# Layer 1's weights split and its expert rows filled during layer 0, later waits, four output buffers

## The diff under test

Layer 0's program gets two more kinds of work. A stage W loads four weight chunks of layer 1 in each of rounds 0 to 2, splits them on ScalarE (hi) and VectorE (lo), and stores the halves in DRAM. Each of 16 rounds also writes a sixteenth of `d_sorted` (2,176 rows of 1,028 bytes) with pad rows. Between the layers only constants are loaded and folded; h2's halves are loaded and awaited before TensorE's first round, the attention weights and biases are loaded in round -3 and awaited at their first use, and the rows of ones move to round -2. The experts write no pads and have four token and output buffers.

```diff
-L_OF = {"P": 1, "M": 0, "T": -1, "X": -2}
+L_OF = {"P": 1, "M": 0, "T": -1, "X": -2, "W": 0}
+PREP_ROUNDS, PREP_PER_ROUND = 3, 4
@@ def layer0_order():
         if c == 0:
-            order += [("P", "x_ld", 0), ("T", "xr_ld", 0)]
+            order += [("P", "x_ld", 0), ("T", "xr_ld", 0), ("P", "pad", 0)]
+        order += [("W", "prep_ld", c // 2)] if c % 2 == 0 else [("W", "prep", c // 2), ("W", "prep_st", c // 2)]
@@ def layer0_sequences, sync
+                    if stage == "W":
+                        if not isinstance(base, int):
+                            continue
+                        n = PREP_PER_ROUND * add + i
+                        src, dst, _, _, _, width = chunk(n)
+                        if n == PREP_PER_ROUND and kind == "prep_ld":
+                            for d, plain in table_parts:
+                                sp.dma_start(d, plain).then_inc(S["table_out"], 16)
+                        if kind == "prep_ld":
+                            sp.wait_ge(S["prep_lo"], n)
+                            sp.dma_start(prep_raw[:, 0:width], src).then_inc(S["prep_in"], 16)
+                        elif kind == "prep_st":
+                            sp.wait_ge(S["prep_lo"], n + 1)
+                            sp.dma_start(dst, prep[:, :, 0:width].bitcast(F32)).then_inc(S["prep_out"], 16)
+                    elif kind == "pad":
+                        sp.dma_start(seq(pad_rows, stage), pad[:, :, :].to_broadcast([P, CAP // SEQ, PAY])).then_inc(S["pad_out"], 16)
...
+            sp.wait_ge(S["pad_set"], 2)
+            sp.dma_start(d_sorted[EXPERTS * CAP:, :].rearrange("(n p) w -> p n w", p=P),
+                         pad[:, :, :].to_broadcast([P, TILES, PAY])).then_inc(S["pad_out"], 16)
             run(sp, rounds)
@@ scalar
+                    if kind == "prep" and isinstance(base, int):
+                        n = PREP_PER_ROUND * add + i
+                        _, _, x, hi, _, _ = chunk(n)
+                        act.wait_ge(S["prep_in"], 16 * (n + 1))
+                        act.wait_ge(S["prep_out"], 16 * n)
+                        nc.scalar.copy(hi, x).then_inc(S["prep_hi"], 1)
@@ vector
+                    if kind == "prep" and isinstance(base, int):
+                        n = PREP_PER_ROUND * add + i
+                        _, _, x, hi, lo, _ = chunk(n)
+                        dve.wait_ge(S["prep_hi"], n + 1)
+                        nc.vector.tensor_tensor(lo, x, hi.bitcast(F32), ALU.subtract).then_inc(S["prep_lo"], 1)
@@ def attention, sync
-            sp.wait_ge(S["ones_set"], 1)
-            for j in range(HPG):
-                for t in range(TILES):
-                    sp.dma_start(ck[SPLIT_ROWS:P:32, j, cut(t)].bitcast(F32), ones_row[0:ROWG, :]).then_inc(S["ones_in"], 16)
+            def rest_of_weights():
+                for part, dst in enumerate((w_hi, w_lo)):
+                    sp.dma_start(dst[:, 0:B_GZ * P].bitcast(F32), d_b[:, part, :]).then_inc(b_loaded, 16)
...
+            def rows_of_ones():
...
             def rounds(base, add, now):
+                if isinstance(base, int) and add == -3:
+                    rest_of_weights()
+                if isinstance(base, int) and add == -2:
+                    rows_of_ones()
@@ tensor; ScalarE and VectorE wait in the same way
                         if kind == "mqk":
+                            if not looped:
+                                pe.wait_ge(b_loaded, 16 * (2 + ROWG * HPG))
...
+            pe.wait_ge(f_loaded, 32)
             run(pe, rounds)
@@ def experts
-        XB, WB = 5, 4
+        XB, WB, OB = 5, 4, 4
...
-            sp.wait_ge(S["tails_i"], 1)
-            for e in range(EXPERTS):
-                v = sp.value_load(tails_i[0:1, e:e + 1], min_val=e * CAP, max_val=e * CAP + BATCH * SEQ)
-                sp.dma_start(rows_at(v), pad[:, :, :]).then_inc(S["pad_out"], 16)
             sp.wait_ge(S["plan_i"], 1)
             def load_rows(k):
                 v = sp.value_load(plan_i[0:1, 1, k:k + 1], min_val=0, max_val=EXPERTS * CAP)
-                if k == 0:
-                    sp.wait_ge(S["pad_out"], 16 * (EXPERTS + 1))
...
-                if k >= 2:
-                    dve.wait_ge(S[f"out_out{k % 2}"], 16 * TILES * (k // 2))
-                nc.vector.tensor_copy(token[:, k % 2, :], xt[k % XB][:, :, 2 * P]).then_inc(S["token"], 1)
+                if k >= OB:
+                    dve.wait_ge(S[f"out_out{k % OB}"], 16 * TILES * (k // OB))
+                nc.vector.tensor_copy(token[:, k % OB, :], xt[k % XB][:, :, 2 * P]).then_inc(S["token"], 1)
@@ def layer1, the block of constants
-                at = B_AT["bq"]
-                for g in range(ROWG):
-                    for j in range(HPG):
-                        sp.dma_start(qk_bias[32 * g + j:32 * g + 32:HPG, :],
-                                     d_cols[32 * g + DH1 * j:32 * g + DH1 * j + DH1, at:at + 2]).then_inc(ins_done, 16)
-                sp.wait_ge(ins_done, (6 + ROWG * HPG) * 16)
+                for dst, src in ((f_w3[:, :], HANDED["plain"][:, A_W3 * P:]), (w3_row[:, :], HANDED["rows"][:, 2, :]),
+                                 (f_scale[:, :], HANDED["cols"][:, A_AT["h2s"]:A_AT["h2s"] + HID])):
+                    sp.dma_start(dst, src).then_inc(w3_in, 16)
+                for part, dst in enumerate((f_hi, f_lo)):
+                    sp.dma_start(dst[:, :].bitcast(F32), d_f[:, part, :]).then_inc(f_loaded, 16)
+                sp.wait_ge(ins_done, 6 * 16)
+                sp.wait_ge(w3_in, 48)
...
-        prepare_weights(nc, "b", d_split, w_hi, w_lo,
-                        [(0, B_MQ, None), (B_MQ, 2, None), (B_MV, 1, None)], by_dim=(B_MQ,))
-
-        expert_table(nc, d_split, d_plain, d_cols, d_b2, d_table)
```

More of the change, by code:

```diff
@@ L159, in layer0_sequences @@
 def layer0_sequences(nc, psum, w_hi, w_lo, w_plain, col, bias, half_bias, decay, rows, ident, s1_half, s12_half, minus_half, eps,
-                     d_x, d_x1, d_g1):
+                     d_x, d_x1, d_g1, d_sorted, prep_chunks, table_parts):
     with ExitStack() as ctx:
@@ L214, in layer0_sequences @@
         ga = sb("ga", [P, HID, SEQ])
+        pad = sb("pad", [P, 1, PAY])
+        prep_raw = sb("prep_raw", [P, HID * P])
+        prep = sb("prep", [P, 2, HID * P], F32R)
         TOK, RING = 7, (0, 1, 2, 3, 4, 5, 6)
@@ L224, in bank @@
             return psum[:, bank_of[u], :]
-        sems("x_in", "xr_in", "x1_out", "g1_out")
+        sems("x_in", "xr_in", "x1_out", "g1_out", "pad_set", "pad_out", "prep_in", "prep_hi", "prep_lo", "prep_out", "table_out")
         sems("P_filled", "M_filled", "T_filled", "wo_done")
@@ L243, in live, with chunk @@
         def live(r):
-            return [step for step in order if 0 <= r + L_OF[step[0]] < BATCH]
+            return [step for step in order if 0 <= r + L_OF[step[0]] < (PREP_ROUNDS if step[0] == "W" else BATCH)]
+        def chunk(n):
+            src, dst, by_dim = prep_chunks[n]
+            width = src.shape[1]
+            x = prep_raw[:, 0:width]
+            hi, lo = prep[:, 0, 0:width], prep[:, 1, 0:width]
+            if by_dim:
+                x = x.rearrange("p (g j d) -> p g d j", j=4, d=8)
+                hi, lo = (h.rearrange("p (g d j) -> p g d j", d=8, j=4) for h in (hi, lo))
+            return src, dst, x, hi, lo, width
         x_rows = d_x.rearrange("a (t p) d -> a p t d", p=P)
         x1_rows = d_x1.rearrange("a (t p) d -> a p t d", p=P)
+        pad_rows = d_sorted[0:EXPERTS * CAP, :].rearrange("(a n p) w -> a p n w", p=P, a=BATCH)
         block = ctx.enter_context(nc.Block())
@@ L285, in _ @@
             sp.wait_ge(S["g1_out"], 32 * BATCH)
+            sp.wait_ge(S["pad_out"], 16 * (BATCH + 1))
+            sp.wait_ge(S["prep_out"], 16 * len(prep_chunks))
+            sp.wait_ge(S["table_out"], 16 * len(table_parts))
         @block.tensor
@@ L444, in _ @@
         def _(dve):
+            nc.vector.memset(pad[:, :, :], 0.0).then_inc(S["pad_set"], 1)
+            dve.wait_ge(S["pad_set"], 1)
+            nc.vector.memset(pad[:, :, 2 * P:PAY], float(BATCH * SEQ)).then_inc(S["pad_set"], 1)
             def rounds(base, add, now):
@@ L597, in layer0, with layer0_program @@
 def layer0(nc, d_x, d_split, d_plain, d_cols, d_rows, d_ident, d_x1):
-    d_g1 = nc.dram_tensor("g1_scratch", (2, BATCH, P, HID, SEQ), F32, kind="Internal").ap()
-    HANDED.update(split=d_split, plain=d_plain, cols=d_cols, rows=d_rows, g1=d_g1)
+    HANDED.update(x=d_x, split=d_split, plain=d_plain, cols=d_cols, rows=d_rows, ident=d_ident, x1=d_x1)
+def layer0_program(nc, d_x, d_split, d_plain, d_cols, d_rows, d_ident, d_x1, d_g1, d_sorted, prep_chunks, table_parts):
     with ExitStack() as ctx:
@@ L680, in layer0 @@
         layer0_sequences(nc, psum, w_hi, w_lo, w_plain, col, bias, half_bias, decay, rows, ident, s1_half, s12_half, minus_half, eps,
-                         d_x, d_x1, d_g1)
+                         d_x, d_x1, d_g1, d_sorted, prep_chunks, table_parts)
 GH, GDK, GDV = 4, 32, 64
@@ L833, in attention @@
```

(149 more changed lines are left out.)

6 lines of the change are left out of this document (3 added, 3 removed).

## What the kernel has to compute

```python
x = L0_attn_x
xn = _layernorm(x)
x = x + _L0_attn_ref(xn, ...) + _L0_ffn_ref(xn, ...)     # layer 0
xn = _layernorm(x)
x = x + _L1_attn_ref(xn, ...) + _L1_ffn_ref(xn, ...)     # layer 1

# _L0_attn_ref: state = decay * state + k_t * v_t over 512 steps, 16 heads of 64; projection; gelu feed-forward
# _L0_ffn_ref:  gated 128->512, then h1 and h2 (512->512, gelu), then w3 (512->128)
# _L1_attn_ref: gated linear attention, 4 heads, chunks of 64
# _L1_ffn_ref:  softmax attention, 16 heads of 8, a layer norm, then
expert_idx = jnp.remainder(jnp.floor(keys).astype(jnp.int32), N_EXPERTS)          # 4 experts
for e in range(N_EXPERTS):
    h = jax.nn.relu(x @ W1[e] + b1[e])
    y = h @ W2[e] + b2[e]
    ff_out = ff_out + jnp.where((expert_idx == e)[..., None], y, 0.0)
return _layer_norm(x + ff_out, ln2_g, ln2_b)
```

## The kernel as it stood

| | us |
|---|---|
| median of 3 runs (lowest, highest) | 2840.47 (2833.76, 2849.42) |
| the profiled execution, and its span | 2849.79, 2848.0 |
| busy in the span: TensorE, VectorE, ScalarE, GpSimd | 2449.7, 1950.3, 1341.5, 590.4 |
| 900 to 920 (layer 0): TensorE, VectorE, ScalarE busy | 20.00, 16.73, 8.36 |
| 970 to 1040 (between the layers): TensorE, VectorE busy | 1.94, 15.50 |
| 2680 to 2720 (experts): TensorE, VectorE, GpSimd busy | 38.87, 24.15, 20.74 |

### Profiler output for the unedited kernel

One profiled execution on the slowest core, in us unless ns is written; L12 is line 12 of the kernel. 1 busy time (PEld: TensorE's weight loads), 2 busy tenths in 40 slices (PEclk: granted clock), 3 DMA queues, 4 the chain that ended last, 5 costly groups with the idle time before them and its releaser, 6 DMA issues. The chain is left out here.

```text
span 2848.0 us, 45288 instructions
## 1 busy us (share of the span) xinstructions
PE 2449.7 (86%) x14654; PEld 1706.2 (60%) x14654; DVE 1950.3 (68%) x3710; ACT 1341.5 (47%) x1914; POOL 590.4 (21%) x630
## 2 busy tenths in 40 slices
PE   3999999999999418999889988899888989997486
PEld 3788888888888316654545555555455555553475
DVE  3788888888888212666777777777777877661365
ACT  1444444444444011265666656656566665554242
POOL 0111121121120000112122221222212222121266
PEclk9999999999999668999999999999999999998698
DMA  2112112112111133322343233432344322310562
GB/s 78 38 41 78 44 41 77 44 41 73 48 41 56 47 128 104 109 66 84 112 128 91 82 102 116 129 89 77 100 123 126 92 81 75 82 38 19 187 203 85
DMA packets 158734, 240.07 MB, mean 84 GB/s; under 512 B 21080, under 2 KB 116905, under 8 KB 150064
## 3 DMA queue, kind: packets, MB, share of 16 engines
q1 hardware_dynamic: 153136, 226.23, 26.2%
q0 software_dynamic: 5504, 12.63, 1.2%
HBM read 145.38 MB, written 94.95 MB: 84 GB/s over the span
## 5 line engine op out<-in xcount | busy, mean ns | idle before, releaser
L1499 DVE TENSOR_REDUCE c_row_max<-b_psum 128x2 f32<-128x1024 f32 x512 | 624.8, 1220 | 288.9 <-PE b_psum L1213 286.3
L1348 ACT ACTIVATE c_prob<-b_psum 128x1024 f32<-128x1024 f32 x512 | 525.7, 1027 | 378.6 <-PE b_psum L1231 373.0
L1231 PE MATMUL b_psum<-c_cq,c_ck 25*128 25x512 f32 x1024 | 264.1, 512 | 76.6 <-ACT c_prob L1348 72.9
L1213 PE MATMUL b_psum<-c_bk,c_bq 24*128 24x512 f32 x1024 | 265.3, 513 | 63.3 <-DVE c_row_max L1499 56.8
L1241 PE MATMUL b_psum<-c_prob,c_v_aug 128*32 128x512 f32 x2048 | 288.6, 637 | 0.1
L1231 PEld LDWEIGHTS b_psum<-c_cq,c_ck 25*128 25x128 f32 x1024 | 97.4, 187 | 256.3 <-ACT c_prob L1348 149.5
L315 PE MATMUL a_psum<-a_yT_hi,a_w_hi 128*128 128x512 f32 x512 | 206.2, 403 | 7.1 <-issue 4.7
L315 PE MATMUL a_psum<-a_yT_lo,a_w_hi 128*128 128x512 f32 x512 | 203.0, 396 | 0.0
L315 PE MATMUL a_psum<-a_yT_hi,a_w_lo 128*128 128x512 f32 x512 | 203.0, 396 | 0.0
L1103 PE MATMUL b_psum<-c_g_hi,b_f_hi 128*128 128x512 f32 x256 | 114.8, 448 | 66.5 <-DMA c_g_lo<-g_scratch 64.5
L464 DVE TENSOR_TENSOR_SCAN a_st_sb<-a_decay,a_kv_sb 128x512 f32<-128x512 f32 x128 | 157.4, 1230 | 4.4
(11 more groups left out here) (302 smaller groups left out, 5607.4 us busy)
## 6 DMA issues: line engine op xcount, KB each, us to landing
g_scratch<-a_g_hi SPq DMA_DIRECT2D x16, 1024.0 KB, 4.0
g_scratch<-a_g_lo SPq DMA_DIRECT2D x16, 1024.0 KB, 6.9
c_g_hi<-g_scratch SPq DMA_DIRECT2D x16, 1024.0 KB, 6.9
c_g_lo<-g_scratch SPq DMA_DIRECT2D x16, 1024.0 KB, 9.0
stack_scratch<-c_qk_hi SPq DMA_DIRECT2D x256, 64.0 KB, 1.6
d_wt<-expert_scratch SPq DMA_DIRECT2D x19, 834.0 KB, 6.2
c_bq<-stack_scratch SPq DMA_DIRECT2D x128, 96.0 KB
c_bk<-stack_scratch SPq DMA_DIRECT2D x128, 96.0 KB
```

What stands on the lines that cost most here:

```text
L1213: mm = nc.tensor.matmul(psum[:, MAX + x, :], bq[r, j, cut(t)], bk[r, j, :], start=True, stop=True)
L1231: mm = nc.tensor.matmul(psum[:, SCORE + x, :], ck[r, j, cut(kb)], cq[r, j, :], start=True, stop=True)
L1348: nc.scalar.activation(prob[:, i % 4, :, :], psum[:, SCORE:SCORE + 2, :], ACT.Exp, scale=DH1 ** -0.5).then_inc(S["exp"], 1)
L1499: nc.vector.tensor_reduce(row_max[:, t, at:at + 3:2], psum[:, MAX:MAX + 2, :], AX.X, ALU.max).then_inc(S["row_max"], 1)
```

## On the chip

The edit saved 2.7% of the run time.

The changed kernel takes 2764.06 us (four runs, 2755.12 to 2767.58), the kernel before 2837.11 (four runs, 2831.9 to 2849.42): ratio 0.9727, 95% interval 0.9696 to 0.9758. The prediction was 2764.

A forecast was written before the change was run, and what follows sets the result against it. The prediction took TensorE's gap between layers and the pad writes to be on the path, with buffer waits partly so; 61 + 9 + 16 - 10 = 76 us saved gives 2764 us, range 2742 to 2788.

The forecast's parts named there:

- The gap: Between the layers, TensorE's idle 84.3 us shrinks to constants, fold and first load: about 61 us saved, all on the path.
- The pad writes at the experts' start: At the experts' start, first rows load at 2665.6 though the plan is ready at 2656.5; removing pad writes saves 9 us.
- The four buffers: In the experts, four buffers remove VectorE's 34.0 us wait for old stores, but only 16 us comes out.
- Layer 0's price: In layer 0, twelve splits cost VectorE about 8 us and first chunks wait behind 2.2 MB of fill: 10 us lost.
- The other side: In layer 0, 36 MB of fill delay loads and stores over 5 us in each of 16 rounds: about 2845 us.

## Looking back

### Why the prediction was right

**Main cause.** The change wins by emptying the time between the layers, in which TensorE waited for weights to be loaded, split and stored block by block. The idle gap fell from 84.3 to 24.4 us, 59.9 us. With only the weights prepared between the layers again, and the rest of the change kept, the gap was 83.5 us and the kernel took 2809.5 us instead of 2764.1. By the profiled executions the two differ by 42.3 us: the gap is 59.1 us longer, layer 0 is 10.9 us shorter without the early splits and table copies, and attention is 5.6 us shorter, for which scatter is the reason at least in part (below).

**The gap: predicted 61 us, measured 59.9.** The forecast kept the constants, their fold into weights and the first load of g1. The fold ended 13.1 us after the last layer-0 matmul, 2.5 sooner than put; the first load took 11.1 us to its use, not the 7.5 read from the trace before. That load is now issued 4.6 us after the second of two loads of split weights, 1 MB each; that these made it slower is likely, but was not tested alone. The two errors nearly cancel.

**The pad writes at the experts' start: predicted 9 us, measured 9.7.** From the start of attention's last four scatters to the first load of rows it took 26.7 us, and 17.1 after. With the pad writes put back, and the fill taken out, it was 25.7.

**The four buffers: predicted 16 us, measured 19.9.** The step was to give back only part of VectorE's 34.0 us of waiting for old stores, since TensorE's group of 6.8 us and GpSimd's of 6.5 follow close behind. That is what happened: GpSimd's groups now come 6.8 us apart and VectorE waits for TensorE. With two buffers put back alone the wait returned (37.8 us) and the experts took 181.1 us instead of 162.5. The size was 3 to 4 us low: sixteen group periods on GpSimd took 8.03 us each before and 6.80 after, 19.6 us in all, where 16 us is what twelve of them would give at the 8.1 and 6.8 us that the prediction named.

**Layer 0's price: predicted 10 us, measured 9.6, in the main for another reason, so that this term came out by luck.** The prediction charged twelve splits about 8 us on a VectorE that was 84% busy, and the wait of each round's first chunk behind the fill. The splits cost 2.0 to 3.5 us: with all of them in place rounds 0 and 1 took 53.9 and 55.7 us when the table copies were spread out, against 51.9 and 55.7 before, and 51.5 and 54.6 with the fill and no splits. The wait for a first chunk did come, but in one round of three, and not for the fill alone. Of the 9.6 us, 6.3 fell in round 1. There SyncE issues a 2.2 MB fill, then twelve copies into the experts' table (four of 256 KB, the others smaller) for 14.2 us, then the round's first chunk load; ScalarE waits for that chunk in order, and VectorE, idle for 9.27 us, behind it. With the copies spread over the round, and the first chunk ahead of them, VectorE's idle time fell to 3.10 us and the round from 62.0 to 55.7 us; with the fill removed and the copies left in place the round took 55.6. The prediction had not looked at the copies at all. About 2.2 us more lie at the start, where the fill goes out around the first load of x (VectorE's wait for it is 4.41 to 4.65 us in the four kernels with the fill, 3.03 and 3.09 in the two without), and 1.2 in round 0.

The Trainium skill, in "DMA: Bandwidth & Descriptors", section "Queues, rings and completion order", says that each DMA engine takes the descriptors of a queue's ring in order. The trace agrees in kind: the fill took 14.4 us (median) from issue to landing, and the chunk loads, some of them issued behind it, took up to 11.7 us to land, against 7.4 with the fill removed.

**The other side: fill that delays every round.** The prediction named over 5 us in each of 16 rounds, 2845 us, as the way to no gain. It did not occur. From VectorE's statistics of the fourth x, in round 2, to layer 0's last matmul it took 777.5 us before and 777.4 with the fill: the twelve of the sixteen fills that are issued in this time cost layer 0 nothing.

**What the sum did not hold.** Attention was 4.7 us shorter in the profiled execution. This cannot be put down to the change: the same attention code took 1591.2 us in the kernel before and 1581.0 in the one with the weights prepared between the layers again. That the weights' last loads and the rows of ones were moved into attention's first rounds cost at most 3.5 us there, and nothing that stands out from scatter. And the fill, as built, earns nothing net: with it replaced by the old pad writes the kernel took 2765.0 us instead of 2764.1, for layer 0 was 9.2 us shorter and the experts' start 8.7 us longer. Most of that 9.2 is the stall it shares with the copies.

**How close the time came is luck.** The four terms measured 59.9 + 9.7 + 19.9 - 9.6 = 79.9 us in the profiled executions, where 76 were predicted; the medians differ by 73.1. Runs of the kernel before alone lie up to 23 us apart (2829.7 to 2852.8 us in eleven), so agreement to the microsecond says little. That each of the three gains was found in the stage for which it was predicted, and within 4 us, says more.

### To carry to other kernels

A time between two stages in which the busiest engine waits on a chain of loads and blocks can be won by moving that work under a busy stage: count what must stay (constants, first load) and take the rest, here 59.9 of 84.3 us. The price was here less the moved arithmetic (2.0 to 3.5 us) than the order in one DMA queue (6.3 us): look at what is issued between a round's start and the load that an in-order engine waits for first, and put copies that nobody waits for soon behind that load. For buffers, give back only the part of a wait down to the next engine's period: here removing a wait of 34.0 us gave 18.6 to 19.9.

### Not expected of the hardware

How long SyncE needs to issue a copy depends here on what it has issued just before. The same twelve copies took 7.7 us, 0.60 to 0.68 each, when no fill was ahead, and 14.2 us, the first of them 3.76, behind a fill of 2.2 MB just issued; when a chunk load was moved into that first place, it was the load whose issue took 3.67 us. With the fill removed no chunk load took more than 1.23 us to issue. Whether the fill's bytes or the number of its rows (2,176) do this, no run tells apart.
